# One recommendation tower: another table is taken for half of the tiles, and the last layers are reordered

## The diff under test

The picked table that is built for tiles 2 and 3 only, and gathered for tiles 0 and 1, is the fourth (1250 rows, ten chunks) and no longer the last (1000 rows, eight chunks). Where tile 3's features follow layer 1 of tile 2, the transposes of h1 of tile 2 leave the place between the feature groups and go behind the second product job of tile 3. In the last tile the bias matmuls of layer 2 stand ahead of the transposes of the pairs, the second part of layer 1 finishes one half of the columns before it begins the other, layer 2 finishes its first half before its second, and the transposes of y stand between the two halves of h1's.

```diff
--- before.py
+++ after.py
@@ -54,10 +54,10 @@
         return slots[:-1] + [slots[-1] + [1 + NG]] if t < T // 2 else slots
 
     def slot_of_pick(k):
-        return 1 + NG + (k + 1) % NK
+        return 1 + NG + (0 if k == HALF else k + 1 if k < HALF else k)
 
     def picked_from(k):
-        return 0 if k < NK - 1 else T // 2
+        return T // 2 if k == HALF else 0
 
     def chunk_rows(j):
         first_m, end_m, fs = PAIR_CHUNKS[j]
@@ -269,7 +269,7 @@
                 more = t + 1 < T
                 product(t, 0)
                 product(t, 1)
-                if 0 < t and more:
+                if t > 0:
                     turn_h1(t - 1)
                 if more:
                     turn(t + 1, 0)
@@ -288,9 +288,7 @@
                     turn_within(t + 1, 4)
                 l1(t)
                 if t == T - 2:
-                    turn(t + 1, 3)
-                    turn_h1(t)
-                    for g in range(4, len(slots_of(t + 1))):
+                    for g in range(3, len(slots_of(t + 1))):
                         turn(t + 1, g)
             turn_h1(T - 1)
             l2(T - 1)
@@ -402,7 +400,7 @@
                         if s > 0:
                             i = table_of_slot[s]
                             pool.indirect_dma_start(
-                                out=rows[:, t % 2, s, :], out_offset=None, in_=(gathered_tables + picked_tables[-1:])[s - 1],
+                                out=rows[:, t % 2, s, :], out_offset=None, in_=(gathered_tables + picked_tables[HALF:HALF + 1])[s - 1],
                                 in_offset=bass.IndirectOffsetOnAxis(ap=ids_sb[:, t, i:i + 1].bitcast(U32), axis=0),
                             ).then_inc(gathered[t][g], 16)
 
@@ -507,14 +505,13 @@
                 if t == T - 1:
                     for who in range(2):
                         pe.wait_ge(products_taken[who], (t + 1) * JOBS - 1)
+                    bias()
                     turn_pairs(t, 0)
                 for n, part in enumerate(h1_parts(t)):
                     for x, w in ((dense_hi, w1d_hi), (dense_hi, w1d_lo), (dense_lo, w1d_hi)):
                         pe.matmul(ps_h1_of(t, n), x[:], w[:, h1_cols(part)], start=(x is dense_hi and w is w1d_hi), stop=False)
                 if t < T - 1:
                     turn_pairs(t, 0)
-                else:
-                    bias()
 
             def turn_pairs(t, n):
                 part = z_parts(t)[n]
@@ -531,28 +528,32 @@
                 parts = [(ps_h1_of(t, n), h1_cols(part)) for n, part in enumerate(h1_parts(t))]
                 if t == 0:
                     pe.wait_ge(w1_lo_ready, 2)
+                kinds = ((z_hi_ready, z_hi, (w1z_hi, w1z_lo)), (z_lo_ready, z_lo, (w1z_hi,)))
                 for n, part in enumerate(z_parts(t)):
-                    for ready, z, weights in ((z_hi_ready, z_hi, (w1z_hi, w1z_lo)), (z_lo_ready, z_lo, (w1z_hi,))):
+
+                    order = ([(kind, half) for kind in kinds for half in range(len(parts))] if n == 0 else
+                             [(kind, half) for half in range(len(parts)) for kind in kinds])
+                    for (ready, z, weights), half in order:
+                        into, cols = parts[half]
                         pe.wait_ge(ready, t + n + 1)
-                        for into, cols in parts:
-                            for j in range(part.start, part.stop):
-                                for w in weights:
-                                    last = pe.matmul(into, z[0:chunk_rows(j), j, :], w[0:chunk_rows(j), j, cols],
-                                                     start=False, stop=(z is z_lo and j == CH - 1))
-                            if z is z_lo and part.stop == CH:
-                                last.then_inc(l1_done, 1)
-                        if t == T - 1 and n == 0 and z is z_hi:
+                        for j in range(part.start, part.stop):
+                            for w in weights:
+                                last = pe.matmul(into, z[0:chunk_rows(j), j, :], w[0:chunk_rows(j), j, cols],
+                                                 start=False, stop=(z is z_lo and j == CH - 1))
+                        if z is z_lo and part.stop == CH:
+                            last.then_inc(l1_done, 1)
+                        if t == T - 1 and n == 0 and z is z_hi and half == 1:
                             turn_pairs(t, 1)
                         if t < T - 2 and z is z_hi:
                             turn(t + 1, 4)
 
             def turn_h1(t):
-                if t == T - 1:
-                    pe.wait_ge(y_ready, t)
-                    for n in range(t):
-                        last = pe.transpose(ps_g[0:1, 2, n * P:(n + 1) * P], y[:, n:n + 1], ident[:])
-                    last.then_inc(y_turned, 1)
                 for n, part in enumerate(h1_parts(t)):
+                    if n == 1:
+                        pe.wait_ge(y_ready, t)
+                        for i in range(t):
+                            last = pe.transpose(ps_g[0:1, 2, i * P:(i + 1) * P], y[:, i:i + 1], ident[:])
+                        last.then_inc(y_turned, 1)
                     pe.wait_ge(h1_ready, t + n + 1)
                     wait_ring(pe, "h1", t, n)
                     for c in range(part.start, part.stop):
@@ -565,8 +566,8 @@
                     pe.wait_ge(w2_lo_ready, 1)
                 elif t < T - 1:
                     pe.wait_ge(h2_sum, t)
-                for ready, part_of_h1t, weights in ((h1t_hi_ready, h1t_hi, (w2_hi, w2_lo)), (h1t_lo_ready, h1t_lo, (w2_hi,))):
-                    for n, part in enumerate(h1_parts(t)):
+                for n, part in enumerate(h1_parts(t)):
+                    for ready, part_of_h1t, weights in ((h1t_hi_ready, h1t_hi, (w2_hi, w2_lo)), (h1t_lo_ready, h1t_lo, (w2_hi,))):
                         pe.wait_ge(ready, t + n + 1)
                         for c in range(part.start, part.stop):
                             for w in weights:
@@ -848,6 +849,7 @@
 
 
 PICKED = 10
+HALF = 3
 
 
 def kernel(**inputs):
@@ -860,7 +862,7 @@
     by_size = sorted(range(len(names)), key=lambda i: inputs[names[i]].shape[0])
     picked = sorted(by_size[:PICKED])
     by_gather = sorted(by_size[PICKED:])
-    table_of_slot = [None] + by_gather + picked[-1:] + picked[:-1]
+    table_of_slot = [None] + by_gather + [picked[HALF]] + picked[:HALF] + picked[HALF + 1:]
     nf = len(table_of_slot)
 
 
```

## The computation

```python
B, NUM_EMBS, D = 512, 26, 128
e = stack([tbl_f[ids[:, f]] for f in range(26)], axis=1)   # tables of 1000 to 125000 rows
T = concatenate([r_dense[:, None, :], e], axis=1)          # 27 features
Z = einsum('bnd,bmd->bnm', T, T)                           # all pairs
z = Z[:, iu0, iu1]                                         # those with n < m, 351 of them
h = concatenate([z, r_dense], axis=1)
h = maximum(h @ W_top1 + b_top1, 0)                        # 479 x 512
h = maximum(h @ W_top2 + b_top2, 0)                        # 512 x 256
y = h @ W_top3                                             # 256 x 1
```

## The kernel as it stood

| | before |
|---|---|
| time, median of 3 runs | 125.53 us (125.41 to 127.06) |
| time of the profiled execution | 125.89 us |
| its span | 124.1 us |
| TensorE matmuls busy | 115.0 us (93%), 703 instructions |
| VectorE busy | 86.3 us (70%), 207 |
| ScalarE busy | 70.3 us (57%), 120 |
| GpSimd busy | 78.0 us (63%), 78 |
| moved by DMA | 15.00 MB |

### Its profile

The page is one execution under the profiler, slowest core; times in us unless marked ns, Lnnn a source line. Parts: engine busy times, 40 slices in busy tenths (PEclk is TensorE's granted clock), DMA queues, the critical chain, the costliest instruction groups (busy, mean ns, idle before and its releaser), DMA issues.

```text
span 124.1 us, 2043 instructions
## 1 busy us (share of the span) xinstructions
PE 115.0 (93%) x703; PEld 95.6 (77%) x703; DVE 86.3 (70%) x207; ACT 70.3 (57%) x120; POOL 78.0 (63%) x78
## 2 busy tenths in 40 slices
PE   6999987999999999979998999999999797999992
PEld 6966554667888887769977799968999466997970
DVE  5395959999999999948985367871477714467321
ACT  4176347688999998954751747243382512354150
POOL 6578788788888978888878787777777720000000
DMA  3889999995897898942212221212212110000000
GB/s 73 268 209 257 219 216 240 226 262 149 231 271 209 197 177 319 361 143 63 63 42 63 48 55 50 55 50 53 61 49 57 42 42 5 0 0 0 0 5 1
DMA packets 7380, 15.00 MB, mean 121 GB/s; under 512 B 1869, under 2 KB 3527, under 8 KB 7370
## 3 DMA queue, kind: packets, MB, share of 16 engines
q1 hardware_dynamic: 5114, 10.28, 31.3%
q0 software_dynamic: 2112, 4.33, 14.1%
q10 hardware_dynamic: 144, 0.26, 0.6%
HBM read 14.86 MB, written 0.00 MB: 120 GB/s over the span
## 4 chain that ended last, share of the span: by engine, by line
PE 59%; DVE 18%; DMA 9%; SPq 4%; ACT 4%; issue 3%; ACTq 0%; DVEq 0%
PE ps_g L494 24%; PE ps_g L463 12%; DVE onehot L628 10%; DMA ids_bc<-ids_by_table 9%; PE ps_h L540 9%; DVE table_lo L636 5%; PE ps_t L477 4%; PE ps_h L573 2%; PE ps_t L527 2%; SPq L357 2%; PE ps_t L560 2%; SPq L355 1%; ACT z_hi L820 1%; PE ps_h L513 1%; PE ps_g L573 1%
## 5 line engine op out<-in xcount | busy, mean ns | idle before, releaser
L404 POOL DMA_INDIRECT rows<-tbl,ids_sb x66 | 75.3, 1141 | 21.0 <-issue 19.8
L628 DVE TENSOR_SCALAR onehot<-ids_bc,row_ids 125x512 fp32r<-125x512 int32 (+1 forms) x78 | 33.4, 470 | 5.0 <-DMA ids_bc<-ids_by_table 5.0
L463 PE MATMUL ps_g<-onehot,table_hi 125*128 125x512 f32 (+1 forms) x88 | 33.4, 394 | 1.1 <-DVE onehot L628 0.9
L463 PE MATMUL ps_g<-onehot,table_lo 125*128 125x512 f32 (+1 forms) x88 | 33.5, 401 | 0.5 <-DVE table_lo L636 0.3
L494 PE MATMUL ps_g<-feat 128*128 128x104 f32 x256 | 30.3, 275 | 1.6 <-ACT feat L413 0.8
L494 PEld LDWEIGHTS ps_g<-feat 128*128 128x128 f32 x256 | 29.4, 192 | 2.6 <-ACT feat L413 1.7
L463 PEld LDWEIGHTS ps_g<-onehot,table_lo 125*128 125x128 f32 x88 | 16.5, 188 | 8.3 <-DVE table_lo L636 5.2
L431 DVE COPY gram<-ps_g 27x208 f32<-27x208 f32 (+1 forms) x34 | 12.3, 363 | 12.9 <-PE ps_g L494 12.3
L463 PEld LDWEIGHTS ps_g<-onehot,table_hi 125*128 125x128 f32 x88 | 16.5, 190 | 5.0 <-issue 1.7
L431 ACT COPY gram<-ps_g 27x208 f32<-27x208 f32 (+1 forms) x34 | 10.7, 314 | 16.2 <-PE ps_g L494 16.0
L413 ACT COPY feat<-ps_t 128x512 f32<-128x512 f32 (+2 forms) x14 | 13.2, 943 | 8.3 <-PE ps_t L477 8.2
(11 more groups left out here) (92 smaller groups left out, 114.6 us busy)
## 6 DMA issues: line engine op xcount, KB each, us to landing
table<-tbl SPq DMA_DIRECT2D x6, 448.0 KB
ids_bc<-ids_by_table SPq DMA_DIRECT2D x8, 256.0 KB, 5.5
table<-tbl SPq DMA_DIRECT2D x3, 560.0 KB
rows<-tbl,ids_sb POOLq DMA_INDIRECT x66, 2.7
w1z_sb<-w1z SPq DMA_DIRECT2D x2, 512.0 KB, 7.6
w_sb<-w SPq DMA_DIRECT2D x1, 512.0 KB, 9.5
table<-tbl SPq DMA_DIRECT2D x6, 52.0 KB
table<-tbl SPq DMA_DIRECT2D x1, 280.0 KB
```

The costliest lines, as they stand in the source:

```text
L404: pool.indirect_dma_start(out=rows[:, t % 2, s, :], out_offset=None, in_=(gathered_tables + picked_tables[-1:])[s - 1], in_offset=bass.Ind ...
L463: mm = pe.matmul(ps_g[:, k % 4, b:B], (table_hi, table_lo)[part][0:n, k % TABLES, i * D:(i + 1) * D], onehot[0:n, chunk(k, i) % RING, b:B] ...
L628: dve.tensor_scalar(onehot[0:n, chunk(k, i) % RING, b:B], ids_bc[0:n, k % RAW, b:B], row_ids[c][0:n, i:i + 1], None, ALU.is_equal).then_in ...
```

## Expected

The prediction took VectorE and TensorE as nearly tied in the picks, with waits for single results from 101.4 us on. It summed 0.4 - 0.4 - 1.0 = -1.0 us to 124.5 us, range 123.4 to 125.5.

## On the chip

The edit saved 0.71% of the run time.

| | before | after |
|---|---|---|
| median of all runs | 126.71 us (20 runs; the three of the table above gave 125.53) | 124.86 us (20 runs) |
| ratio after / before | | 0.9929, 95% interval 0.9902 to 0.9957 |
| VectorE's first one-hot of the third table to the first product | 35.70 us | 37.62 us, 0.97 of it a wait for ids |
| first product to layer 1 of tile 2 on z | 44.22 us | 44.18 us |
| from there to the products of tile 3 | 5.80 us | 4.88 us |

The account below looks back on a forecast made before the run.

Parts of the forecast that it names:

- The picks: Ten tables multiplied by one-hots, up to the first product: the other table choice was to cost a net +0.4 us.
- queue of matmuls behind the last table_lo: End of the picks: three TensorE matmuls, 0.23 instead of 0.12 us apart, costing about what VectorE gained.
- The other terms of the picks: VectorE ends 0.25 us earlier (-1.17 fourth table, +0.92 last); the copy into feat takes 1.09 instead of 0.61 us.
- The wider copy: Before the first product: the copy into feat becomes 512 wide, 1.09 instead of 0.61 us, and the product waits for it.
- Between the last tiles: Tile 3's products wait only for VectorE's feat copy, starting 0.85 us earlier; net -0.4 us with the transposes.
- The four transposes: h1's transposes, moved between tile 3's products, were to take 0.44 us there.
- Tail: End of the last tile: bias moved into a wait, earlier first relu, fewer l2 matmuls left behind; -1.0 us together.
- the bias matmuls: Last tile, layer 2: two matmuls, 0.43 us in the chain, move into the wait before 113.3 us; -0.4 us.

## Review

### Why the prediction came near in its sum, and which of its terms failed

The kernel became 0.7% faster (0.9 us, interval 0.5 to 1.2) because of the reordering: from the start of layer 1 of tile 2 on z to the end it takes 24.22 us instead of 25.69. By the traces the other table gave part of that back. A fall of 1.0 us, from 125.53 to 124.5, had been forecast. The picks below are the ten tables that TensorE multiplies with one-hots; their time is counted from the third table's first one-hot to the first product. Part by part:

- **The picks: +0.4 us forecast, +0.8 to +0.95 measured, and more where transfers are late. This is the step that failed.** Its main term was the queue of matmuls behind the last table_lo. The prediction said that three matmuls stand there, 0.11 us longer each (0.33), and that they cost about what VectorE gained. Where 0.25 to 0.33 us had been put, +0.57 was measured: ScalarE's copy into feat starts 1.69 us after the last table_lo began instead of 1.12. The queue begins one piece earlier: from the second-last piece on seven matmuls follow. At 0.12 us each the first four are done just as the last piece is ready (fourth matmul at 52.74 us, piece ready at 52.83, fifth at 52.88). At 0.23 us each TensorE starts the fifth 0.36 us after the last piece is ready, so it ends the table itself. With the last table's matmuls narrowed to 256 columns and all else as in the change the 1.69 us became 1.16, and the first product came 0.67 us earlier than in the change (35.98 instead of 36.65 us, without its wait for ids). The Trainium skill (TensorE: Matmul & The Clock Gate, "Wait — 56ns, not 53.3ns?") states 215.7 ns from start to start for 512 columns at full clock; this trace agrees roughly, with 0.23 us.
- **The other terms of the picks.** VectorE was to end 0.25 us earlier (1.17 less for the fourth table, 0.92 more for the last); it ended 0.06 to 0.21 earlier in four traces, not at all in the profiled execution of 125.60 us, and 0.44 later in that of 126.74, their waits for ids taken off. The wider copy was to cost 0.48 us (1.09 instead of 0.61); it costs 0.40, as the first product starts 1.06 us after the copy's start instead of 0.66, and with the copy halved 0.64. The terms as they were written also add up to +0.56 (0.33 + 0.48 - 0.25) and not to the +0.4 that went into the sum.
- **Transfers, which the prediction left out.** In two profiled executions of the change VectorE waited for ids_bc: 0.60 and 0.45 us in one, where the first product came 38.12 us after the third table's first one-hot instead of 35.70, and 0.97 us in the other, where it came after 37.62. The kernel before had no such wait after 18.5 us. The DMA engines were busy 0.83 to 0.97 of the time there, so little was left for an earlier or larger load; that this is why is argued and not shown. With most of the ids of the last six tables not loaded the change showed no such wait, yet its first product still came 0.76 us later than before. So transfers are not the main cost; they add to it in some executions.
- **Between the last tiles: -0.85 forecast, -0.92 measured.** The products of tile 3 no longer wait for relu, h1's transposes and h1t_hi, but for VectorE's copy into feat: 4.88 us after tile 2's layer 1 on z begins, before 5.80. The four transposes cost 0.44 us of TensorE's time among the products, as forecast, so -0.48 is left where -0.4 was forecast.
- **Tail, from the transposes of the last pairs to the end: -1.0 forecast with the bias, -1.12 measured** (9.68 instead of 10.80 us), but the bias matmuls, which were to vanish in the wait ahead of these transposes, are not wholly free. Between the start of tile 3's products and the transposes of the last pairs it is 0.57 us longer instead of 0.44: layer 2 of tile 2 (1.45 us) and the bias (0.43) fill the wait for gram, zb and zc and overrun it by 0.17 us. The wait was 1.71 us long, they need 1.88. With that about -1.0 is left.

The kernel with the reordering alone had 24.33 us from tile 2's layer 1 on z to the end, the kernel before 25.69, the change 24.22: 1.4 to 1.5 us gained, as the forecast said (1.4). Its ratio to the kernel before was 0.9893, with an interval of 0.9821 to 0.9964, which holds that of the change. The kernel with the other table alone starts its first product 0.91 us later by its trace, but its times do not show it: its two fastest runs took 124.96 and 125.25 us, beside 124.68 and 125.34 of the kernel before.

By these parts the sum is -0.5 to -0.6 us without a wait for transfers, half of the forecast and at the small end of the measured interval. That the whole time fell by 0.9, so near the forecast 1.0, is therefore partly luck. What the rest is stays open, since other waits (for gathered rows 0.6 us in one trace, for ids 1.0 in another) and the start of the third table (16.64 to 18.49 us) come and go between executions.

### What to carry to other kernels

When a producer and a consumer are nearly tied, count the consumer's queue from each piece that the producer hands over and not from the last alone: seven matmuls behind the second-last piece set the end here, not three behind the last. Put the narrow item last, where its consumer's queue and its copy stand in the chain: the width saved in the fourth table was worth at most VectorE's 1.17 us, while the same width at the end cost VectorE's 0.92, 0.57 for the queue and 0.40 for the copy. Work that needs nothing new goes into a known wait only up to the length of that wait: here 1.71 us took 1.88 us of work.

### What the runs showed of the hardware that was not expected

TensorE's clock can fall at this place. In the change with TensorE multiplying only 256 of the 512 columns of the last table, the granted clock was half the full one, 1.2 instead of 2.4 GHz, for the first products, which start at 54.01 us:

```profile
core 0: us, PE busy (x) PEld busy (x) DVE busy (x) ACT busy (x) POOL busy (x), PEclk, DMA share, GB/s
52.00:54.00 2.00, 0.88 (x6) 0.52 (x4) 1.43 (x2) 1.08 (x2) 1.70 (x2) 1.00 0.35 99
54.00:55.00 1.00, 0.99 (x6) 0.99 (x7) 0.00 (x0) 0.81 (x1) 0.69 (x2) 0.67 0.00 0
55.00:56.00 1.00, 1.00 (x6) 1.00 (x6) 0.00 (x0) 0.00 (x0) 0.69 (x2) 0.50 0.23 66
56.00:57.00 1.00, 1.00 (x6) 1.00 (x6) 0.00 (x0) 0.00 (x0) 0.94 (x1) 0.50 0.25 66
57.00:58.00 1.00, 1.00 (x8) 1.00 (x8) 0.39 (x2) 0.41 (x2) 0.75 (x1) 0.63 0.23 66
```

(Windows; PEclk, the third column from the end, is the granted clock.) TensorE had been busy for 0.88 of 2.00 us just before. Its 32 first products took 5.45 us instead of 3.82, which is more than the 0.67 us that the narrower matmuls gained. The 1.13 us without work just before do not set it apart: in the change as it is TensorE was idle for 1.10 us and busy for 0.90 of 2.00 us before the same products, and the clock stayed at 1.00. One thing that does differ is the stretch ahead of that: in the 2.00 us before it TensorE was busy for all 2.00 in the change as it is, and for 1.31 with the narrowed matmuls. That this brought the clock down is not shown. Six of the ten executions of that kernel had the mean granted clock of 0.986 that this one had. The Trainium skill (TensorE: Matmul & The Clock Gate, "HAM oscillation — how this bites in real kernels") says that a wait for DMA between groups of matmuls can bring the clock down, so that the next group starts at half; this trace agrees in the level, with its 0.50, after a wait for ScalarE's copy and not for a DMA.
